# Cross attention: both groups of value sums of a step stand together in TensorE's order

### What is the reference?

```python
# x: (16, 748, 128) after a layer norm; H = 8 heads of D = 16; halfB = 8
q = (x @ q_w.T).reshape(B, N, H, D)
kv = (x @ kv_w.T).reshape(B, N, 2, H, D)
k, v = kv[:, :, 0], kv[:, :, 1]
k = jnp.concatenate([k[halfB:], k[:halfB]], axis=0)   # the other half of the batch
v = jnp.concatenate([v[halfB:], v[:halfB]], axis=0)
scores = jnp.einsum('bnhd,bmhd->bhnm', q, k) / jnp.sqrt(jnp.float32(C))
prob = jax.nn.softmax(scores, axis=-1)
out = jnp.einsum('bhnm,bmhd->bndh', prob, v).reshape(B, N, C)
h = h + out
```

### Which lines change?

The second group of sums moves from behind score 3 to directly behind the first group. One ring item that stood behind the first group now stands ahead of it, and the item between score 3 and the second group is folded into the rest. No work is added or left out; VectorE's, ScalarE's and GpSimd's orders stay.

```diff
                         score_one(u, slot, s, 0)
                         some(2)
                         score_one(u, slot, s, 1)
-                        some(1)
+                        some(2)
                         sums(0)
+                        sums(1)
                         some(2)
                         score_one(u, slot, s, 2)
                         some(1)
                         score_one(u, slot, s, 3)
-                        some(1)
-                        sums(1)
                         some(len(todo))
```

### What does the profiler show before the change?

How to read it: one execution, slowest core, us unless ns; L and a number is a source line. 1 busy time by engine, 2 the same in 40 slices (tenths; PEclk the granted TensorE clock), 3 DMA queues, 4 the chain that set the end, 5 groups by cost and what they waited for, 6 DMA issues and landing times. The chain is left out here.

```text
span 3454.1 us, 56269 instructions
## 1 busy us (share of the span) xinstructions
PE 2832.6 (82%) x16922; PEld 2253.4 (65%) x16922; DVE 2397.9 (69%) x4399; ACT 1872.1 (54%) x3098; POOL 999.8 (29%) x873
## 2 busy tenths in 40 slices
PE   8975999999999994199999977886431269999995
PEld 8974666556566653199999967885320148888883
DVE  4545888888888867789999955774730046678785
ACT  3342566666666663188888843443210047777773
POOL 0042000000000002045555533331257710056564
PEclk9987999999999997599999978997655579999997
DMA  1057444444444410023322214003021100067766
GB/s 52 27 199 207 62 62 61 59 55 56 54 61 61 61 22 25 22 80 86 87 86 84 87 50 167 0 0 132 28 85 48 50 26 1 1 215 241 237 214 214
DMA packets 149262, 290.48 MB, mean 84 GB/s; under 512 B 23006, under 2 KB 77981, under 8 KB 142220
## 3 DMA queue, kind: packets, MB, share of 16 engines
q1 hardware_dynamic: 135564, 264.13, 31.4%
q0 software_dynamic: 13568, 24.75, 2.1%
HBM read 203.15 MB, written 87.11 MB: 84 GB/s over the span
## 5 line engine op out<-in xcount | busy, mean ns | idle before, releaser
L840 DVE TENSOR_REDUCE part_max<-to_dve 128x1 f32<-128x374 f32 (+1 forms) x1536 | 744.2, 541 | 164.3 <-PE to_dve L750 148.8
L902 ACT ACTIVATE probs<-score 128x748 f32<-128x748 f32 x768 | 579.7, 794 | 405.0 <-PE score L770 403.3
L750 PE MATMUL to_dve<-k_stack,q_stack 127*128 127x374 f32 (+1 forms) x1536 | 508.9, 377 | 31.9 <-DMA k_stack<-k_parts 31.8
L2458 DVE TENSOR_TENSOR m_hid_lo<-m_hid,m_hid_hi 128x512 fp32r<-128x512 f32 x408 | 288.9, 709 | 300.7 <-issue 176.6
L750 PEld LDWEIGHTS to_dve<-k_stack,q_stack 127*128 127x128 f32 (+1 forms) x1536 | 272.3, 189 | 300.0 <-DVE part_max L840 251.9
L770 PE MATMUL score<-q_stack,k_stack 128*128 128x374 f32 x1536 | 395.3, 340 | 0.0
L1357 DVE TENSOR_TENSOR f_hid_lo_c<-f_hid_c,f_hid_hi_c 128x748 fp32r<-128x748 f32 x256 | 349.2, 1373 | 43.1 <-ACT f_hid_hi_c L1340 41.0
L786 PE MATMUL o_sum<-probs,v_sb 128*17 128x374 f32 (+1 forms) x3072 | 315.8, 483 | 16.4 <-ACT o_cols L893 14.0
L1253 POOL TENSOR_TENSOR f_acc_c<-f_acc_c,f_gate_c 128x748 f32<-128x748 f32 x112 | 252.8, 2257 | 259.5 <-DVE f_gate_c L1373 259.2
L2354 POOL DMA_INDIRECT e_sums<-m_gated,m_row_in x216 | 214.1, 991 | 391.8 <-DVE m_gated L2476 273.3
L680 POOL TENSOR_TENSOR h<-h,o_rows 128x256 f32 (+2 forms) x96 | 49.6, 533 | 946.0 <-DVE o_rows L863 946.0
(11 more groups left out here) (412 smaller groups left out, 6432.6 us busy)
## 6 DMA issues: line engine op xcount, KB each, us to landing
m_weights<-e_records SPq DMA_DIRECT2D x54, 1028.0 KB
f_gate_c<-c_gates SPq DMA_DIRECT2D x128, 374.0 KB, 3.4
q_stack<-q_parts SPq DMA_DIRECT2D x128, 187.0 KB, 5.6
k_stack<-k_parts SPq DMA_DIRECT2D x128, 187.0 KB, 9.5
e_slots<-blank SPq DMA_DIRECT2D x54, 260.0 KB, 3.7
m_row_in<-e_slots SPq DMA_DIRECT2D x54, 260.0 KB
m_weights<-e_sums SPq DMA_DIRECT2D x16, 640.0 KB
e_records<-rec_parts SPq DMA_DIRECT2D x16, 512.0 KB, 3.9
```

The source lines that it names most:

```text
L750: last = pe.matmul(ring[bank][0:ROWS[c], 0:HALF], q_stack[its_slot][0:MAX_ROW, head, c * P:c * P + ROWS[c]], k_stack[its_slot][0:MAX_ROW, ...
L840: dve.tensor_reduce(part_max[0:ROWS[c], head, c, half:half + 1], ring[bank][0:ROWS[c], 0:HALF], AX.X, ALU.max).then_inc(used, 1)
L902: act.activation(probs[:, s % 2, head, :, :], score[e % 2][:, :, 0:HALF], ACT.Exp).then_inc(prob_done, 1)
L2458: dve.tensor_tensor(hid_lo[:, f % RING, :], hid[:, f % RING, :], hid_hi[:, f % RING, :].bitcast(F32), ALU.subtract).then_inc(lo_done, 1)
```

### How fast was the old version?

| what | value |
|---|---|
| time, median of 3 runs | 3449.5 us (3449.36 to 3452.16) |
| the profiled execution's own time | 3455.87 us |
| span of its profile | 3454.1 us |
| TensorE matmul busy | 2832.6 us (82%) |
| VectorE busy | 2397.9 us (69%) |
| ScalarE busy | 1872.1 us (54%) |
| exponentials L902, first and last start | 350.7 and 1302.7 us |
| probes L750, 1536 | 508.9 us busy |
| sums L786, 3072 | 315.8 us busy |
| row maxima L840, 1536 | 744.2 us busy, 541 ns each |

### Did it help?

The kernel now needs 1.4% more time.

The new order took 3500.37 us (median of four, 3490.61 to 3500.92) against 3449.43 us: ratio 1.0142, 95% interval 1.0122 to 1.0163, so 51 us slower. The profiled execution took 3500.46 us with a span of 3498.7 us.

The account below looks back on a forecast made before the run. TensorE was taken to bound the stage. Against 20 us from saved switches stood added waits; six steps were taken as 1.2 us longer together, 32 units as 38 us, giving 3487 us, 8 in 10 between 3458 and 3518.

Parts of the forecast that it names:

- TensorE bounds the stage, and only waits and switches count: Attention stage: TensorE busy 236.4 of 240 us, so only what lies between its matmuls, or a new wait, counts.
- The saved switch: Each step, full-array matmuls to 17-column sums and back: second group 0.7 us instead of about 0.8; 192 steps give 20 us.
- ScalarE's chain through scores 2, 3, 0 and 1: Each step: scores without sums between them wait for the exponential two scores earlier; chain 4.88 us against 4.65.
- from score 1 to the sums, 0.59 us plus 0.17 for one more probe: Last link of the 4.88 us chain: from score 1 to the next sums 0.59 us, plus 0.17 for one more probe.
- VectorE running dry in the doubled sums: Beside the paired sums, VectorE with three banks starves half a microsecond, worst in steps with output transposes and the maximum.
- The waits for the copy of the sums: Two steps of a unit: sums also wait for the o_cols copy (0.46 us) behind score 0's exponential; chain grows 0.3.
- 1.2 us a unit: Attention: six steps of a unit taken as 1.2 us longer together, 32 units as 38 us.
- The way to the other side: Sums overlap better, VectorE's old waits go, ScalarE's chain just fits: 0.15 us a step won, 3420 us; faster 0.13.

### Why the prediction had the total and not the main cause

**The main cause of the 51 us is the wait for a bank of VectorE's ring, made by the one ring item that the change moved ahead of the sums.** TensorE hands VectorE each probe (a score block of which VectorE takes the row maxima) in one of three banks, the ring, and can fill a bank again only when VectorE is done with it; the change put one such ring item more ahead of the sums. With that item moved alone, the two groups of sums still apart, the kernel took 3504.25 us, 52.1 us over the kernel before. With the pair of sums but the item left where it was, it took 3469.95 us, 20.8 us over, so beside the pair the item makes 30 of the 51 us. With row maxima over half the columns, which lets VectorE give banks back sooner, the new order was 13.6 us slower than the old order with the same maxima. In the new order's trace the last probe ahead of the sums waits 0.26 us for a bank in a plain step and 0.54 us in a step with output transposes.

ScalarE's chain, four scores in a row that each wait for the exponential two before, is the second part. Halved exponentials alone took 10 us off the penalty (51 to 40.5), but on top of halved maxima they took another 30 us off (from 13.6 us slower to 16.6 us faster). In the plain step 1 to 2, 0.40 us longer in the new order, either halving left under 0.2 us of the loss.

The prediction was 3487 us with a range of 3458 to 3518, slower at 0.78; 3500.4 us came out. Point by point:

- **TensorE bounds the stage, and only waits and switches count.** Right: the span of the sums grew by 50.3 us while busy time in the same 240 us fell on TensorE (236.4 to 230.1 us), VectorE and ScalarE. The Trainium skill, Perfetto Trace Analysis, Identifying the Most-Contended Engine, says that matmul busy share is a poor measure of how near TensorE is to its best. The trace agrees: at 236.4 of 240 us busy each step of the old order still held a removable switch of 0.31 us.
- **The saved switch, put at 0.1 us a step, 20 us in all.** Right in kind, too small by a factor of three: with a probe placed between the two groups, one switch more came to 0.31 us, 60 us over 192 steps. A second group costs 0.63 us right behind the first, and 0.94 us apart from it, where the prediction had 0.7 and 0.8. The Trainium skill, TensorEngine Tiling, Key Properties, states that changing the tiling mode drains TensorE. This agrees with the trace, in which the next full weight load stands idle 0.62 us behind each run of 17-column sums, one group or two; what the 0.31 us is made of, no run shows.
- **ScalarE's chain through scores 2, 3, 0 and 1 sets the plain step at 4.88 us.** The wait is there: the first score of a step, score 0, waits 0.52 us for an exponential, and the chain from the sums up to score 1 came to 4.02 us where the terms gave 4.12. (The 4.65 us that it was held against is a step with the transposed maximum; the fully plain one took 4.62.) But it is not the main term of the outcome. With exponentials over half the columns in both orders, the new one was still 40.5 us slower.
- **The step that failed: from score 1 to the sums, 0.59 us plus 0.17 for one more probe.** The 0.59 was read from score 3 to the second group; from score 1 it was 0.60 and 0.63 us before, near enough. But the moved item was priced as one matmul. The stretch measured 1.00 us in place of 0.76, since the item had to wait for a bank, and 0.62 us with the item left behind the sums; in the steps with output transposes the item cost more. The prediction did name the ring, but for VectorE running dry in the doubled sums, half a microsecond. VectorE does idle 5.51 us beside the six pairs of a unit, but as long, 5.64 us, with the item left behind the sums, where the plain step took 4.72 us in place of 5.02. What the item's place adds is that TensorE meets a full bank just ahead of the sums.
- **The waits for the copy of the sums would grow by 0.3 us in two steps of a unit.** Wrong: TensorE's weight loads of the sums waited 24.2 us for that copy in 720 us before and 5.7 us after, and the step from 0 to 1 kept its time (5.09 and 5.07 us). With the item left where it was they waited 20.5 us, so the item's wait covers it.
- **1.2 us a unit.** It measured 1.50: four steps 0.27 to 0.46 us longer, two unchanged. The 1.2 is not the sum of the terms: 0.23 us in each of six steps and 0.3 in two more would be 2.0 us, 63 us in all, and no working leads from there to 38. That the total came near is partly luck. The prediction had 20 us won by the switch and so 58 lost in waits; with the switch at 60 us, the 51 measured mean some 110 us of waits (an estimate from those two numbers). The prediction had both too small, and the two errors nearly cancelled.
- **The way to the other side, 3420 us, if the waits went.** It did not happen, but the premise is real: with exponentials and maxima both halved in both orders, the new order was 16.6 us faster (3399.1 against 3415.7 us).

Open: how the 20.8 us of the pair without the item divide between ScalarE and VectorE. In its plain step ScalarE's four exponentials (3.06 us) and VectorE's eight maxima (3.73 us) both run without a gap, and halving one engine's work there was not tried.

### What carries over to other kernels?

In an in-order queue that feeds a slower engine through a small ring, an item is not priced by its own length: what counts is whether its bank is free when its turn comes. Keep the ring's items evenly spread between long stretches that use no bank. When two runs of different work are joined on TensorE to save a switch, keep every other position fixed, or the move of one small matmul can cost more than the switch gives.

### What was not expected?

- One switch from full matmuls to the 17-column sums and back costs 0.31 us at full granted clock, almost two of the 0.17 us probes, although the trace of the kernel before shows TensorE busy for 236.4 of 240 us.
- Moving one 0.17 us matmul by a few places, with the same work and all other order kept, cost 52 us over the kernel, 0.27 us a step.
- The long idle stretch of the engine that is fed is no measure of what the feeding costs. With both groups of sums together VectorE idled 5.51 us a unit beside them where the kernel took 3500 us, and 5.64 us where it took 3470 us, with the one item left behind the sums.
